# Maxima of the scores as a row of the queries' stack, and scores two sequences ahead, in the 8-wide-head attention stages

### Which function is being tuned?

```python
q, k, v = heads(h @ wq), heads(h @ wk), heads(h @ wv)      # 16 heads, 8 wide
scores  = einsum('bhqd,bhkd->bhqk', q, k) / sqrt(8)
scores  = where(mask, scores, -inf)
attn    = softmax(scores, axis=-1)                          # the row's maximum is subtracted
out     = einsum('bhqk,bhkd->bhqd', attn, v)
x       = x + merge(out) @ wo + bo
```

### What was edited?

The maxima of a sequence are no longer subtracted by matmuls of their own. The key stacks hold -1 in row 49 of each half, and the transposed maxima, copied to bf16 by ScalarE, are moved by two DMAs, issued by ScalarE, into row 49 of each half of the queries' stack. The scores by query use rows 0 to 48 of a half, the scores by key rows 0 to 49. The scores by query and the maxima run two sequences ahead instead of one.

```diff
+TOP_ROW = 1 + DH * sum(n for _, _, n in RUNS)
-                nc.vector.memset(m.k_stack[p][:], 0.0)
+                nc.vector.memset(m.k_stack[p][:], -1.0)
...
-        half_rows = (slice(0, KS), slice(KS, 2 * KS))
+        top_in = s.top_in0, s.top_in1
+        score_rows = [slice(KS * r, KS * r + TOP_ROW) for r in range(2)]
+        all_rows = [slice(KS * r, KS * r + TOP_ROW + 1) for r in range(2)]
...
         @block.scalar
+            def top_by_head(n):
+                act.wait_ge(s.top_mm, n + 1)
+                if n > 1:
+                    act.wait_ge(top_in[n % 2], 32 * (n // 2))
+                nc.scalar.copy(top_t[n % 2][:], tr_ps[:, 0:T]).then_inc(s.top_t, 1)
+                act.wait_ge(s.top_t, n + 1)
+                for r in range(2):
+                    row = KS * r + TOP_ROW
+                    nc.scalar.dma_start(q_stack[n // G % 2][row:row + 1, :, T * (n % G):T * (n % G + 1)],
+                                        top_t[n % 2][KS * r:KS * r + HJ, :]).then_inc(top_in[n % 2], 16)
...
+            top_by_head(0)
+            top_by_head(1)
             for n in range(NB):
...
                 exps(n, 1)
+                if n + 2 < NB:
+                    top_by_head(n + 2)
...
         @block.vector
-            def top_by_head(n):
-                dve.wait_ge(s.top_mm, n + 1)
-                nc.vector.tensor_copy(top_t[n % 2][:], tr_ps[:, 0:T]).then_inc(s.top_t, 1)
...
-            for half in range(2):
-                tops(0, half)
-            top_by_head(0)
+            for n in range(2):
+                for half in range(2):
+                    tops(n, half)
             for n in range(NB):
                 g, b = n // G, n % G
                 if n > 1:
                     divide(n - 2)
-                if n + 1 < NB:
-                    tops(n + 1, 0)
+                if n + 2 < NB:
+                    tops(n + 2, 0)
                 between(g, b, 0)
-                if n + 1 < NB:
-                    tops(n + 1, 1)
-                    top_by_head(n + 1)
+                if n + 2 < NB:
+                    tops(n + 2, 1)
                 between(g, b, 1)
...
         @block.tensor
             def turn_tops(n):
                 pe.wait_ge(s.s_free, 2 * n + 2)
                 if n > 0:
-                    pe.wait_ge(s.ht, min(n - 1 + AHEAD + 1, NB))
+                    pe.wait_ge(s.top_t, n)
+                pe.wait_ge(s.ht, min(max(n - 2, -1) + AHEAD + 1, NB))
                 nc.tensor.transpose(tr_ps[:, 0:T], top[n % 2][:], m.ident[:]).then_inc(s.top_mm, 1)

             def scores_by_key(n, half):
                 p, b = n // G % 2, n % G
-                pe.wait_ge(s.top_t, n + 1)
+                if half == 0:
+                    pe.wait_ge(top_in[n % 2], 32 * (n // 2 + 1))
...
                 for t in range(QUAD):
-                    j = QUAD * half + t
                     for r in range(2):
-                        rows = half_rows[r]
-                        nc.tensor.matmul(t_ps[:, BANK * r + T * t:BANK * r + T * (t + 1)],
-                                         k_stack[p][rows, j, T * b:T * (b + 1)],
-                                         q_stack[p][rows, j, T * b:T * (b + 1)], start=True, stop=False)
-                    for r in range(2):
-                        rows = half_rows[r]
-                        mm = nc.tensor.matmul(t_ps[:, BANK * r + T * t:BANK * r + T * (t + 1)], m.pair_row[rows, j, :],
-                                              top_t[n % 2][rows, :], start=False, stop=True)
+                        j, rows = QUAD * half + t, all_rows[r]
+                        mm = nc.tensor.matmul(t_ps[:, BANK * r + T * t:BANK * r + T * (t + 1)],
+                                              k_stack[p][rows, j, T * b:T * (b + 1)],
+                                              q_stack[p][rows, j, T * b:T * (b + 1)], start=True, stop=True)
                 mm.then_inc(s.t_mm, 1)
...
-            scores(0, 0)
-            scores(0, 1)
-            turn_tops(0)
+            for n in range(2):
+                scores(n, 0)
+                scores(n, 1)
+                turn_tops(n)
             for n in range(NB):
...
                 scores_by_key(n, 0)
                 if more:
-                    scores(n + 1, 0)
+                    scores(n + 2, 0)
...
                 if more:
-                    scores(n + 1, 1)
+                    scores(n + 2, 1)
                 scores_by_key(n, 1)
                 if n > 0:
                     sums(n - 1, 0)
                 if more:
-                    turn_tops(n + 1)
+                    turn_tops(n + 2)
```

More of the change, by code:

```diff
@@ L340, in attention8 @@
                  "q_out", "k_out", "stack0", "stack1", "v_mm", "v",
-                 "s_mm", "s_free", "top_mm", "top_t", "t_mm", "t_free",
+                 "s_mm", "s_free", "top_mm", "top_t", "top_in0", "top_in1", "t_mm", "t_free",
                  "o_mm", "recip", "o_free", "out_mm", "biased", "x", "bn", "stats")
@@ L624, in transposed @@
                     pe.wait_ge(s.ht, k)
-                    pe.wait_ge(s.top_t, k - AHEAD + 1)
+                    pe.wait_ge(s.top_t, k - AHEAD + 2)
                     dst = tr_ps[:, T:2 * T]
@@ L670, in scores @@
                     for r in range(2):
-                        j, rows = QUAD * half + t, half_rows[r]
+                        j, rows = QUAD * half + t, score_rows[r]
                         mm = nc.tensor.matmul(s_ps[:, BANK * r + T * t:BANK * r + T * (t + 1)],
@@ L739, in _ @@
                 transposed(k)
-            scores(0, 0)
-            scores(0, 1)
-            turn_tops(0)
+            for n in range(2):
+                scores(n, 0)
+                scores(n, 1)
+                turn_tops(n)
             for n in range(NB):
                 g, b = n // G, n % G
-                more, front = n + 1 < NB, g + 2 < NG
+                more, front = n + 2 < NB, g + 2 < NG
                 scores_by_key(n, 0)
                 if more:
-                    scores(n + 1, 0)
+                    scores(n + 2, 0)
                 if n + AHEAD < NB:
```

### What does the profiler show before the change?

The page is one execution under the profiler, slowest core; times in us unless marked ns, Lnnn a source line. Parts: engine busy times, 40 slices in busy tenths (PEclk is TensorE's granted clock), DMA queues, the critical chain, the costliest instruction groups (busy, mean ns, idle before and its releaser), DMA issues. The chain is left out here.

```text
span 1380.4 us, 34890 instructions
## 1 busy us (share of the span) xinstructions
PE 1144.5 (83%) x13802; PEld 805.5 (58%) x13802; DVE 784.5 (57%) x1583; ACT 627.7 (45%) x1064; POOL 283.0 (21%) x297
## 2 busy tenths in 40 slices
PE   1589998689478988599786589999999999998498
PEld 1256666456246666456475456666666666666366
DVE  5368887623257777635477645565555555555322
ACT  0344443354345453343275764454555444543153
POOL 5434533011323332001163410000000000000131
PEclk9889999989679999999898799999999999999799
DMA  7344343000345453000100111111111111111101
GB/s 256 83 106 95 91 110 82 3 0 1 70 98 113 93 117 75 2 1 1 61 2 0 47 79 45 32 32 40 34 30 34 42 30 30 33 43 31 31 24 38
DMA packets 38351, 73.70 MB, mean 53 GB/s; under 512 B 8096, under 2 KB 24928, under 8 KB 34656
## 3 DMA queue, kind: packets, MB, share of 16 engines
q1 hardware_dynamic: 38240, 72.13, 21.0%
HBM read 40.59 MB, written 14.73 MB: 40 GB/s over the span
## 5 line engine op out<-in xcount | busy, mean ns | idle before, releaser
L535 DVE TENSOR_REDUCE top<-att_s_ps 128x8 f32<-128x1024 f32 x128 | 156.2, 1220 | 73.0 <-PE att_s_ps L672 73.0
L1679 PE MATMUL att_m_ps<-att_ht,w 128*128 128x256 f32 x512 | 122.4, 393 | 12.8 <-ACT att_ht L1515 12.8
L457 ACT ACTIVATE att_probs<-att_t_ps,all_masked_cols 128x1024 f32<-128x1024 f32 x64 | 71.3, 1113 | 114.5 <-PE att_t_ps L699 114.5
L455 ACT ACTIVATE att_probs<-att_t_ps,all_masked_cols 128x1024 f32<-128x1024 f32 x64 | 71.3, 1114 | 108.5 <-PE att_t_ps L699 108.5
L1679 PEld LDWEIGHTS att_m_ps<-att_ht,w 128*128 128x128 f32 x512 | 90.4, 191 | 37.0 <-ACT att_ht L1515 15.4
L1598 DVE RECIPROCAL att_recip<-att_sum_ps 128x512 f32<-128x512 f32 x32 | 107.3, 3353 | 3.0 <-PE att_sum_ps L1747 1.0
L1538 ACT ACTIVATE att_probs<-att_t_ps 128x512 f32<-128x512 f32 x128 | 71.3, 599 | 82.2 <-PE att_t_ps L1723 82.0
L1522 ACT COPY att_qk<-att_m_ps 128x512 f32<-128x512 f32 x128 | 74.9, 585 | 69.9 <-PE att_m_ps L1679 69.9
L1719 PEld LDWEIGHTS att_t_ps<-att_qk 64*128 64x128 f32 x1024 | 77.8, 187 | 44.9 <-issue 28.3
L1719 PE MATMUL att_t_ps<-att_qk 64*128 64x128 f32 x1024 | 95.3, 304 | 0.4 <-DVE att_top_t L1582 0.4
L1498 POOL TENSOR_TENSOR tokens<-tokens,att_gated_bias 128x256 f32 (+1 forms) x16 | 11.7, 730 | 406.1 <-DVE att_xn L282 406.0
(11 more groups left out here) (235 smaller groups left out, 2278.3 us busy)
## 6 DMA issues: line engine op xcount, KB each, us to landing
att_spread<-att_recip SPq DMA_DIRECT2D x256, 64.0 KB, 2.0
q_scratch<-att_q_parts SPq DMA_DIRECT2D x16, 384.0 KB, 2.6
q_stack<-q_scratch SPq DMA_DIRECT2D x32, 192.0 KB
k_scratch<-att_k_parts SPq DMA_DIRECT2D x16, 384.0 KB, 6.1
k_stack<-k_scratch SPq DMA_DIRECT2D x32, 192.0 KB
q_stack<-q_scratch SPq DMA_DIRECT2D x32, 128.0 KB
k_stack<-k_scratch SPq DMA_DIRECT2D x32, 128.0 KB
gates_l<-gate_scratch SPq DMA_DIRECT2D x1, 4096.0 KB, 11.9
```

The costliest lines, as they stand in the source:

```text
L455: e = nc.scalar.activation(out, scores_in, ACT.Exp, scale=m.all_masked[:, n:n + 1, 1])
L535: nc.vector.tensor_reduce(top[n % 2][:].rearrange("p (r k) -> p r k", r=2)[:, :, QUAD * half:QUAD * (half + 1)], s_ps[:].rearrange("p (r h ...
L1679: last = nc.tensor.matmul(m_ps[i % 2][:, C * k:C * (k + 1)], m.w3[:, at:at + 128], ht[:], start=True, stop=True)
```

### How long did it take before?

| what | value |
| --- | --- |
| median of 3 runs | 1385.45 us (1384.62 to 1390.35) |
| the profiled execution | 1382.44 us, span 1380.4 us |
| TensorE matmul busy | 1144.5 us, 83% of the span |
| VectorE busy | 784.5 us, 57% |
| ScalarE busy | 627.7 us, 45% |
| GpSimd busy | 283.0 us, 21% |
| stretch 100 to 200 us (inside the first stage) | TensorE 92.16, VectorE 80.77, ScalarE 47.32 us busy, granted clock 1.00 |
| stretch 440 to 500 us (inside the second stage) | TensorE 54.10, VectorE 44.49, ScalarE 31.54 us of 60, granted clock 1.00 |

### Faster or slower?

Slower: a run takes 2.4% more time than it did.

The changed kernel takes 1419.53 us (1419.41 to 1419.55) against 1385.03 us (1383.07 to 1390.35) of the kernel before beside it: ratio 1.0235, 95% interval 1.0216 to 1.0254. It is 34.5 us slower.

A forecast was written before the change was run, and what follows sets the result against it. The prediction took TensorE, held each step by two waits on VectorE, as the bound. Its terms, -10 us saved and 5 us given back, summed to -5 us: 1380 us, between 1368 and 1394.

The forecast's parts named there:

- What bounds the kernel: Both 8-wide-head stages: TensorE nearly always fed, but held each step by VectorE's second maxima reduction and, without a projection, the division.
- The saved matmuls and VectorE's relief: Both stages: 16 fewer matmuls a sequence save 5 us in projection steps; VectorE's earlier division saves 5 us in 16 to 20 steps.
- The keys land "just about when the new order asks for them": Stacked keys, wanted a sequence earlier, land near 234 us, about when scores ask for them; returns 2 us.
- ScalarE's issues: ScalarE's copy and two DMA issues before the next normalization: at 0.35 us an issue they fit the gaps, costing nothing.
- the strongest one to slower: ScalarE's issues at twice 0.35 us: some 20 steps stall by 0.7 us, about 1394 us; slower overall had chance 0.20.
- The deeper fill: Head of each stage, with scores two sequences ahead: costs 1.5 us net each, 3 us for both.

### Why was the prediction wrong?

The main cause: with scores two sequences ahead, TensorE asks for a group's stacked keys before they have landed. In the changed kernel it waits for them in six groups of each stage, 8.1 us in the first and 13.1 us in the second, and behind several of these waits it runs at half its clock. Running two sequences ahead alone, put into the kernel before, cost 21 us, of which a part is that its two stages also begin their exponentials 4.1 and 4.5 us later; with the bf16 parts of the keys sent to DRAM before the wait to refill the queries' stack, the changed kernel fell from 1419.5 to 1397.1 us.

- **What bounds the kernel** (TensorE, held in each step by the maxima and the division on VectorE): right for the kernel before. In the changed kernel the wait for the maxima's reduction grew from 8.2 to 11.3 us in 150 us of the first stage, the one for the division fell from 6.0 to 0.9, and the new waits, 15.7 us together, became the larger part.
- **The saved matmuls and VectorE's relief, -10 us:** right in kind; the size is not shown. In the changed kernel with the waits for the keys and the normalization taken away, one group of four sequences in the second stage took 23.16 us against 23.81; 0.65 us for each of 16 groups would be 10 us, but over both stages that kernel shows no gain, and its waits for the maxima, 10.8 us, account for 7 to 8 us (an estimate: these waits, less the 3.3 us by which its steps before the last two sequences were longer than before). In the second half of a step the saving did turn into idle time before the transpose, 0.52 us for 0.30.
- **The keys land "just about when the new order asks for them", +2 us:** this is the step that failed. The wait was foreseen and its size was not. The landing was estimated near 234 us, from how the traffic of the stretch looked. By the counts of the stacks' semaphore in the trace of the kernel before, they were complete at 236.02 us, 15.4 us after the queries' loads begin at 220.57. The scores that need them start at 238.66, so the slack was 2.6 us; the new order asks in the step before, where scores start at 233.49, 2.5 us too early. In the changed kernel the same group's scores waited 2.46 us (rows below this list). In another group of the changed kernel 17.0 us pass from the first issue to the end of the wait (207.03 to 224.07). Sending the key parts earlier gave back 22.4 us, where the term had 2. It also left out the clock: the profile before granted 1.00 in the steady steps, and behind a wait of 2.58 us 32 matmuls took 1.94 us instead of 1.08.
- **ScalarE's issues, priced at 0.35 us each and held to fit the gaps:** failed too, in the way named as the strongest one to slower. An issue of the maxima's DMA, 2 KB from eight partitions, holds ScalarE 0.63 us, nearly twice the price taken from the sync engine's rows. The normalization behind two of them makes TensorE wait 6 us in each stage; doing it ahead of them brought 13.5 us. The Trainium skill (DMA: Bandwidth & Descriptors, "Issuing engines are not separate DMA queues") calls the sequencer's time to start a DMA "usually small relative to the DMA itself". In this trace it is not small: two issues held ScalarE 1.29 us, and where nothing else moved, both transfers had landed 2.3 us after the first issue began. The landing of the maxima had no term in the sum; it made TensorE wait 1.7 us in the first stage and 2.1 us in the second.
- **The deeper fill, +3 us for both stages:** too small. The first exponentials of the first stage start at 81.31 us instead of 73.63, and in the second stage, counted from its first operation on ScalarE, 6.1 us later. They wait for two sequences' scores, four DMA issues and, now, the load of the exponential's table, 1.28 us, which before ran while ScalarE had nothing to do (at 62.02 us, now at 80.02). Each stage's end gives back 1.9 us: from the exponentials that open the last sequence but one to the last ones it takes 5.9 us instead of 7.8. That leaves some 10 us.

TensorE's timeline for the third point, first the kernel before, then the changed one:

```profile
233.49 0.39 PE L672 MATMUL att_s_ps<-k_stack,q_stack 64*128 64x128 bf16 x8
...
238.66 0.39 PE L672 MATMUL att_s_ps<-k_stack,q_stack 64*128 64x128 bf16 x8
```

```profile
249.56 0.40 PE L686 MATMUL att_s_ps<-k_stack,q_stack 49*128 49x128 bf16 x8 [2.46 <-DMA k_stack<-k_scratch]
```

So costs that the sum put at 5 us (3 for the fill, 2 for the keys, nothing for ScalarE's issues) came to some 42 to 45: the 34.5 us that the kernel lost and the gain, estimated at 7 to 10 us. With the waits for the keys and the normalization removed, the kernel still took 1390.8 us, 5 us above before. In its profile the two stages took, from the first exponentials to the last, 0.6 us less together than in the profile before, and those first exponentials came 6.7 and 5.3 us later: the rest is the fill.

### What carries over to other kernels?

Looking further ahead moves every input of the work that looks ahead, not only the one it is meant for: list what else the earlier step needs, and measure its landing from the first issue to the end of a wait or by the counts of its semaphore instead of judging it from traffic. A DMA issue is work of its engine: price it by its own shape, and put what another engine waits for ahead of it.

### What was not expected of the hardware?

- In the changed kernel two issues of small DMAs (2 KB each) took 1.29 us of ScalarE as a rule, 0.63 us each, and 1.91 us the first time, while the sync engine's six loads of a stack took 2.12 us as a rule, 0.35 us each, and up to 3.72 us.
- With the key parts sent earlier and the normalization moved ahead of the issues, maxima of 2 KB a DMA, issued at 232.57 us while the stacks were loading, had landed only at 241.0 us, 8.4 us later, where 2.3 us was usual with no such traffic; a whole sequence of headroom did not cover it. The Trainium skill (Trainium Kernel Development and Optimization, "Key Constraints") says that DMAs issued from the sync engine's, ScalarE's and GpSimd's queues run on the same 16 engines and interleave, and the trace agrees: from a queue of their own the maxima landed 0.2 us after the last of the stacks' loads, at 240.8 us.
- The granted clock fell in steady steps only once such waits appeared: mean 1.00 before and 0.89 after between 412 and 555 us. The length of the wait alone does not tell when: behind 1.75 us at 224.07 us the weighted sum took its usual 1.08 us, while behind 1.39 us at 448.15 us and behind 1.09 us at 131.44 us it took 1.85 and 1.94 us.
